# A two-layer decoder on one core: attention loads ordered by stack, batch-wide loads for the 224-key attentions, fewer columns under the window mask, and the residual's bias added one step ahead

**Profiler page.** How to read it: one execution, slowest core, us unless ns; L and a number is a source line. 1 busy time by engine, 2 the same in 40 slices (tenths; PEclk the granted TensorE clock), 3 DMA queues, 4 the chain that set the end, 5 groups by cost and what they waited for, 6 DMA issues and landing times. The chain is left out here.

```text
span 6747.6 us, 108860 instructions
## 1 busy us (share of the span) xinstructions
PE 5562.6 (82%) x32468; PEld 3883.4 (58%) x32468; DVE 2679.4 (40%) x5645; ACT 1902.4 (28%) x3796; POOL 1548.4 (23%) x2652
## 2 busy tenths in 40 slices
PE   9799565889739999976888799999998778965995
PEld 7566243555337777765556355555555766734774
DVE  1455443555211111124553356666655444721002
ACT  0354242343111011002341144444444222511110
POOL 1443232222230000012341122222222212522001
PEclk9899787888869999998869899999999889977998
DMA  3998364343222122124443455445553423523334
GB/s 104 247 266 217 121 192 116 96 105 95 85 69 95 66 92 88 63 91 126 113 115 115 108 120 121 117 115 118 120 121 93 127 82 91 136 78 114 142 141 144
DMA packets 746292, 804.06 MB, mean 119 GB/s; under 512 B 296220, under 2 KB 560928, under 8 KB 737952
## 3 DMA queue, kind: packets, MB, share of 16 engines
q1 hardware_dynamic: 665552, 608.29, 33.6%
q0 software_dynamic: 68832, 172.85, 8.9%
q10 hardware_dynamic: 11760, 21.11, 0.9%
HBM read 586.88 MB, written 214.91 MB: 119 GB/s over the span
## 5 line engine op out<-in xcount | busy, mean ns | idle before, releaser
L1486 DVE TENSOR_REDUCE rec_nmax<-rec_S 112x1 f32<-112x1024 f32 x512 | 627.1, 1225 | 550.3 <-PE rec_S L1375 550.3
L2407 PE MATMUL exp_ring<-exp_hT,exp_w 128*128 128x280 f32 x3072 | 731.8, 400 | 12.7 <-DVE exp_hT L2468 7.9
L2392 PE MATMUL exp_ring<-exp_xT,exp_w 128*128 128x280 f32 x3072 | 730.1, 400 | 4.5 <-DVE exp_o L2484 3.4
L2407 PEld LDWEIGHTS exp_ring<-exp_hT,exp_w 128*128 128x128 f32 x3072 | 581.2, 190 | 158.2 <-DVE exp_hT L2468 9.9
L2392 PEld LDWEIGHTS exp_ring<-exp_xT,exp_w 128*128 128x128 f32 x3072 | 583.8, 190 | 146.6 <-issue 4.5
L1446 ACT ACTIVATE rec_PT<-rec_ST 128x896 f32<-128x896 f32 x512 | 469.5, 917 | 556.8 <-PE rec_ST L1395 556.8
L1408 PE MATMUL rec_O<-rec_PT,rec_V 128*64 128x224 f32 x4096 | 516.4, 375 | 0.5 <-ACT rec_W L1456 0.5
L1394 PE MATMUL rec_ST<-rec_Q,rec_K 96*128 96x224 bf16 x2048 | 448.8, 265 | 0.0
L1395 PE MATMUL rec_ST<-rec_Q,rec_K 98*128 98x224 bf16 x2048 | 446.9, 264 | 0.0
L1375 PE MATMUL rec_S<-rec_K,rec_Q 96*112 96x512 bf16 x1024 | 341.3, 416 | 116.5 <-DMA rec_K<-scr_pk_h 110.4
L1486 DVE TENSOR_REDUCE xat_nmax<-xat_S 112x1 f32<-112x750 f32 x256 | 238.8, 933 | 301.9 <-PE xat_S L1375 300.6
(11 more groups left out here) (373 smaller groups left out, 9849.0 us busy)
## 6 DMA issues: line engine op xcount, KB each, us to landing
exp_w<-in_w SPq DMA_DIRECT2D x64, 1024.0 KB, 9.0
rec_K<-scr_pk_h SPq DMA_DIRECT2D x192, 256.0 KB, 4.6
exp_w<-in_fc SPq DMA_DIRECT2D x32, 1024.0 KB, 8.8
exp_w<-in_pj SPq DMA_DIRECT2D x32, 1024.0 KB, 13.0
rec_K<-scr_pk_m SPq DMA_DIRECT2D x128, 256.0 KB, 5.0
rec_rows<-scr_pv SPq DMA_DIRECT2D x64, 512.0 KB
xat_K<-scr_ck_h SPq DMA_DIRECT2D x96, 187.5 KB, 4.0
rec_K<-scr_pk_l SPq DMA_DIRECT2D x64, 256.0 KB, 6.0
```

The source lines that it names most:

```text
L1486: nc.vector.tensor_reduce(nmax[i][:, a:a + 1], S[:, :, 0:ncb], mybir.AxisListType.XY, ALU.max, negate=True).then_inc(max_done.sem, 1)
L2392: ins = nc.tensor.matmul(bank[:, :hc], w1s[:, c, f * 128:(f + 1) * 128], xT[:, c, s * hc:(s + 1) * hc], start=(c == 0), stop=(c == C - 1))
L2407: ins = nc.tensor.matmul(bank[:, :hc], w2s[:, f, c * 128:(c + 1) * 128], hT[:, f, s * hc:(s + 1) * hc], start=(f == 0), stop=(f == FC - 1))
```

**Timings so far.**

| what | before |
|---|---|
| median of 3 runs (lowest, highest) | 6769.41 us (6767.95, 6772.4) |
| profiled execution, its own time | 6750.41 us |
| its span on the page | 6747.6 us |
| PE (TensorE matmul) busy | 5562.6 us, 82% |
| DVE (VectorE) busy | 2679.4 us, 40% |
| ACT (ScalarE) busy | 1902.4 us, 28% |
| POOL (GpSimd) busy | 1548.4 us, 23% |
| granted TensorE clock, mean | 0.9 |

**Computes.**

```python
# softmax attention, per batch and head (layer 0 over 750 context tokens, layer 1 over
# its own 224 tokens, over 2 x 1024 past tokens, and over a window of 224 context tokens)
attn = softmax(q @ k.T * scale); out = attn @ v
# the window: query i sees keys i-64 .. i and no others
offsets = jnp.arange(-64, 1)[None, :]
idx = q_pos + offsets
scores = jnp.where((idx < 0) | (idx >= S_k), -jnp.inf, scores)
# after three of the attentions (post-norm residual)
x = _layernorm(x + (out @ Wo + bo))
```

**Modification.** In every attention the loads go by stack: K and Q of stack 0, then K and Q of stack 1, each stack with an event of its own. The scores wait for stack 0, the transposed scores for stack 1. The 224-key attentions hold two batches instead of one, load a batch of 16 heads with 13 transfers instead of 52 in four groups, and their loop runs 4 times over 16 pairs instead of 8 times over 8. With the window mask, the 112 queries of a tile are scored against 176 keys instead of 224, the transposed scores take 176 and 112 queries for the two key tiles instead of 224 each, and the value products skip the same columns. In the token stages GpSimd adds the bias for step s + 2 where it added that for step s + 1.

```diff
             def step(it, s, front, back):
-                if front and res is not None:
-                    add_bias(it, s + 1)
+                if front and res is not None and not (isinstance(it, int) and 2 * it + s + 2 >= steps):
+                    add_bias(it, s + 2)
...
 def long_attention(nc, stage, npast, nk, kt, q, k, v, out, consts, shared=False):
-        qk_loaded = [r.event(f"qk_loaded{u}", 16 * 12) for u in range(GB)]
+        qk_loaded = [[r.event(f"qk_loaded{u}{s}", 16 * 6) for s in range(2)] for u in range(GB)]
...
-                    for which, (src, dst, row) in enumerate(((q, Q[u], g), (k, K[u], gk))):
-                        order = ((0, 0, 1), (1, 0, 2)) if which == 0 else ((0, 1, 0), (1, 2, 0))
-                        for s in range(2):
+                    for s in range(2):
+                        for src, dst, row, order in ((k, K[u], gk, ((0, 1, 0), (1, 2, 0))), (q, Q[u], g, ((0, 0, 1), (1, 0, 2)))):
                             for j in range(3):
...
-                                             ).then_inc(qk_loaded[u].sem, 16)
+                                             ).then_inc(qk_loaded[u][s].sem, 16)
...
-                    e = qk_loaded[u]
+                    e = qk_loaded[u][0]
                     pe.wait_ge(e.sem, e.now(it, e.per + (e.per if n >= NP else 0)))
...
+                if n % 2 == 0 and j == 0:
+                    e = qk_loaded[u][1]
+                    pe.wait_ge(e.sem, e.now(it, e.per))
...
 def short_attention(nc, stage, q, k, v, out, consts, mask=None):
+    kw, qw = ((0, T), (0, T)), ((0, T), (0, T))
+    if mask is not None:
+        kw, qw = ((0, TP + 64), (TP - 64, TP + 64)), ((0, TP + 64), (TP, TP))
+    KW, at = kw[0][1], (0, qw[0][1])
+    QW = at[1] + qw[1][1]
+    vw = ((0, 0, T, True), (1, 0, T, False)) if mask is None else ((1, TP, T, True), (0, TP, TP + 64, False), (0, 0, TP, True))
+    GB = 2 * HG
     NP = 2 * GB
-    steps = B
+    steps = B // 2
...
-                                             part[bass.ds(g * 128, 128), :].rearrange("(h p) t -> p h t", p=32)
-                                             ).then_inc(qk_loaded[u].sem, 16)
-                    sp.wait_ge(v_made.sem, v_made.at(it, u - GB))
+                                             part[bass.ds((it * 2 + b) * D, D), :].rearrange("(h p) t -> p h t", p=32)
+                                             ).then_inc(qk_loaded[b][s].sem, 16)
+                    sp.wait_ge(v_made.sem, v_made.at(it, HG * b + HG - 1 - GB))
...
-                        dst = S[:, i, a * T:(a + 1) * T]
-                        ins = nc.tensor.matmul(dst, Q[u][0][0:96, h, a * TP:(a + 1) * TP], K[u][0][0:96, h, :], start=True, stop=mask is None)
+                        dst, keys = S[:, i, a * KW:(a + 1) * KW], slice(kw[a][0], kw[a][0] + KW)
+                        ins = nc.tensor.matmul(dst, Q[b][0][0:96, h, a * TP:(a + 1) * TP], K[b][0][0:96, h, keys], start=True, stop=mask is None)
...
-                        dst = ST[n % 2][:, i, t * T:(t + 1) * T]
+                        dst, cols = ST[n % 2][:, i, at[t]:at[t] + qw[t][1]], slice(qw[t][0], qw[t][0] + qw[t][1])
...
-                for t in range(nt):
+                for x, (t, lo, hi, begin) in enumerate(vw):
                     for i in range(2):
-                        ins = nc.tensor.matmul(O[64 * i:64 * i + 64, 0:T], V[u][:, t, 2 * (n % 2) + i, :], PT[n % 2][:, i, t, :],
-                                               start=(t == 0), stop=(t == nt - 1), skip_group_check=True)
+                        off = at[t] - qw[t][0]
+                        ins = nc.tensor.matmul(O[64 * i:64 * i + 64, lo:hi], V[u][:, t, 2 * (n % 2) + i, :], PT[n % 2][:, i, off + lo:off + hi],
+                                               start=begin, stop=(x == len(vw) - 1), skip_group_check=True)
...
-                nc.vector.tensor_reduce(nmax[w][:, :, :], S[:, :, 0:NA * T].rearrange("p i (a c) -> p i a c", a=NA), X, ALU.max,
+                nc.vector.tensor_reduce(nmax[w][:, :, :], S[:, :, 0:NA * KW].rearrange("p i (a c) -> p i a c", a=NA), X, ALU.max,
```

More of the change, by code:

```diff
@@ L322, in add_bias @@
                     nc.gpsimd.tensor_tensor(res_sb[w][:, i, :], res_sb[w][:, i, :], bz_sb[:, :], ALU.add).then_inc(res_ready.sem, 1)
+            if res is not None:
+                add_bias(0, 0)
             def step(it, s, front, back):
-                if front and res is not None:
-                    add_bias(it, s + 1)
+                if front and res is not None and not (isinstance(it, int) and 2 * it + s + 2 >= steps):
+                    add_bias(it, s + 2)
                 if front and chain:
@@ L1269, in _ @@
             sp.dma_start(ident[:, :], consts["ident"]).then_inc(fixed_loaded, 16)
-            for e in qk_loaded + v_loaded:
+            for e in sum(qk_loaded, []) + v_loaded:
                 sp.sem_inc(e.sem, e.per)
@@ L1531, in short_attention @@
     nk, kt, nt = T, TP, NA
-    GB = HG
+    kw, qw = ((0, T), (0, T)), ((0, T), (0, T))
[5 more added lines that the diff above has]
+    GB = 2 * HG
     NP = 2 * GB
-    steps = B
+    steps = B // 2
     with ExitStack() as ctx:
@@ L1538, in short_attention @@
         identb = r.sb("identb", [128, 128], BF16)
-        Q = [[r.sb(f"Q{u}{s}", [128, 4, T], BF16) for s in range(2)] for u in range(GB)]
-        K = [[r.sb(f"K{u}{s}", [128, 4, nk], BF16) for s in range(2)] for u in range(GB)]
-        rows = [r.sb(f"rows{u}", [kt, nt, 128]) for u in range(GB)]
+        Q = [[r.sb(f"Q{b}{s}", [128, H, T], BF16) for s in range(2)] for b in range(2)]
+        K = [[r.sb(f"K{b}{s}", [128, H, nk], BF16) for s in range(2)] for b in range(2)]
+        rows = [r.sb(f"rows{b}", [kt, HG * nt, 128]) for b in range(2)]
         V = [r.sb(f"V{u}", [kt, nt, 4, 64]) for u in range(GB)]
-        PT = [r.sb(f"PT{w}", [kt, 2, nt, T]) for w in range(2)]
+        PT = [r.sb(f"PT{w}", [kt, 2, QW]) for w in range(2)]
         nmax = [r.sb(f"nmax{w}", [TP, 2, NA]) for w in range(2)]
@@ L1559, in short_attention @@
         fixed_loaded, fixed_made, ones_set = r.sem("fixed_loaded"), r.sem("fixed_made"), r.sem("ones_set")
-        qk_loaded = [r.event(f"qk_loaded{u}", 16 * 12) for u in range(GB)]
-        v_loaded = [r.event(f"v_loaded{u}", 16) for u in range(GB)]
+        qk_loaded = [[r.event(f"qk_loaded{b}{s}", 16 * 6) for s in range(2)] for b in range(2)]
+        v_loaded = [r.event(f"v_loaded{b}", 16) for b in range(2)]
         v_made = Flow(r.sem("v_made"), 1, GB)
@@ L1589, in _ @@
                 sp.dma_start(maskT_f[:, :, :], mask[1]).then_inc(fixed_loaded, 16)
-            for e in qk_loaded + v_loaded:
+            for e in sum(qk_loaded, []) + v_loaded:
                 sp.sem_inc(e.sem, e.per)
[L1592 to L1595, removed]
+            with sp.Fori(0, steps) as it:
+                for b in range(2):
+                    sp.wait_ge(st_done.sem, st_done.at(it, 2 * HG * b + 2 * HG - 1 - NP))
                     sp.nop(nofuse=True)
-                    for which, (src, dst) in enumerate(((q, Q[u]), (k, K[u]))):
-                        order = ((0, 0, 1), (1, 0, 2)) if which == 0 else ((0, 1, 0), (1, 2, 0))
-                        for s in range(2):
+                    for s in range(2):
+                        for src, dst, order in ((k, K[b], ((0, 1, 0), (1, 2, 0))), (q, Q[b], ((0, 0, 1), (1, 0, 2)))):
                             for j in range(3):
@@ L1602, in _ @@
                                 sp.dma_start(dst[s][32 * j:32 * j + 32, :, :],
-                                             part[bass.ds(g * 128, 128), :].rearrange("(h p) t -> p h t", p=32)
-                                             ).then_inc(qk_loaded[u].sem, 16)
-                    sp.wait_ge(v_made.sem, v_made.at(it, u - GB))
+                                             part[bass.ds((it * 2 + b) * D, D), :].rearrange("(h p) t -> p h t", p=32)
+                                             ).then_inc(qk_loaded[b][s].sem, 16)
+                    sp.wait_ge(v_made.sem, v_made.at(it, HG * b + HG - 1 - GB))
                     sp.nop(nofuse=True)
-                    sp.dma_start(rows[u][:, :, :], v[bass.ds(g, 1), :, :].rearrange("o (t p) d -> p (o t) d", p=kt)
-                                 ).then_inc(v_loaded[u].sem, 16)
+                    sp.dma_start(rows[b][:, :, :], v[bass.ds((it * 2 + b) * HG, HG), :, :].rearrange("g (t p) d -> p (g t) d", p=kt)
+                                 ).then_inc(v_loaded[b].sem, 16)
         @block.gpsimd
         def _(pool):
+            for b in range(2):
+                pool.memset(K[b][1][96:98, :, :], 1.0).then_inc(ones_set, 1)
+                pool.wait_ge(ones_set, b + 1)
             for u in range(GB):
-                pool.memset(K[u][1][96:98, :, :], 1.0).then_inc(ones_set, 1)
-                pool.wait_ge(ones_set, 2 * u + 1)
                 pool.memset(V[u][:, :, :, HD:64], 1.0).then_inc(ones_set, 1)
-                pool.wait_ge(ones_set, 2 * u + 2)
```

(44 more changed lines are left out.)

**Estimate beforehand.** The prediction took TensorE as the pacing engine, stopping for loads and other engines. Terms of 165, 50, 40 and 5 us sum to 260, plus 20 for the clock, giving 6490 us, range 6415 to 6575.

**Outcome.** The edit saved 6.9% of the run time.

The kernel after takes 6311.28 us (median of 4 runs, 6285.89 to 6317.93) against 6770.9 us for the kernel before, timed beside it (4 runs): the ratio is 0.9314, with a 95% interval of 0.9288 to 0.934.

What follows compares the result with a forecast made beforehand.

Steps and rivals of the forecast that it cites:

- The stops in the long attentions: Long attentions rec and xat: scores wait for stack 0 alone, gaining 165 of 178.4 us of TensorE's load waits.
- The clock, the step that failed: Transposed-score matmuls in xat (291 ns against 265 in rec): fewer stops may raise the granted clock, 20 us added.
- The token stages: Token stages: bias add a step ahead cuts VectorE's 184.8 us wait, 62.0 us passed to TensorE; 50 us counted.
- The 224-key attentions: 224-key attentions: fewer columns under the mask save 40 us; whole-batch loads save net 5 us.
- The way to be slower: Doubled loop bodies stall instruction supply and bigger transfers delay stores, eating all the gain: 6790 us; slower had chance 0.03.

**Why the prediction was right in direction and too small in size.**

The main cause of the gain is that TensorE no longer stops for loads in the two long attentions, xat over 750 keys and rec over 1024, and so no longer works at half its clock after such stops. With their loads as before, Q first and one event for all twelve transfers of a group, the kernel took 6584 us instead of 6311: 273 us of the 460. Of the two halves of that edit the event per stack alone brings all of it (6310 us with the loads in their old order), and the new order alone brings 204 us (6380 us with the scores waiting for all twelve transfers).

- **The stops in the long attentions.** The prediction counted 165 of 178.4 us of TensorE's waits as gained, because the scores would wait for the six transfers of stack 0 alone, the stack that they read, some 5.5 us instead of 11. All 178.4 went. In the traces of rec the six had landed 6.3 us after the first issue, where all twelve had taken 11.9 (the prediction's 11 counts from the third transfer of Q, which was issued 0.9 us after the first). That stack 0 also goes first, which the prediction named as part of the reason, was not needed: in the old order its six landed after 8.4 us, and of all stops only 4.1 us were left, in xat.
- **The clock, the step that failed.** The prediction saw that the same matmul lasted 291 ns in one long attention and 265 in the other, and added 20 us for it. That is what these 26 ns come to on the 768 matmuls of that one line; the other matmuls of the stage ran at the same clock, and rec, taken as the measure, was slowed itself (262 ns in the kernel after). The two traces put the term at 113 us: TensorE's busy time fell by 71.3 us in xat and by 41.8 us in rec with the same matmuls, while the granted clock rose from 0.86 to 0.98 and from 0.96 to 0.99. After a stop of 2.3 us in xat the clock stood at its lower level, 1.2 GHz, for close to 7 us of full work; divided over the 28 stops there the loss is 2.5 us each, as much as the stop itself, and over the 62 of rec 0.7 us each. That the stop causes it was shown by filling it: with the old loads and useless matmuls ahead of the wait the clock came back to 0.99 and 1.00, and the kernel took 6478 us instead of 6584. The Trainium skill, page "TensorE: Matmul & The Clock Gate", section "HAM oscillation — how this bites in real kernels", describes such a loop, in which each wait for a transfer, some 3 to 5 us there, makes the next tile start throttled. The trace agrees in kind, with 0.50 in the pieces after the stop, and differs in two things: stops of 2.4 us on average were enough here, and not each did it (25 of 28 in xat, 21 of 62 in rec). Reading the granted clock of the two stretches ahead of the prediction would have given the size, by an estimate from the trace before: at 0.86, 564 us of busy time hold about 0.14 x 564 = 79 us that full speed gives back, at 0.96 and 1269 us about 51.
- **The token stages.** The bias add one step ahead was put at 50 us; with it put back the kernel took 6416 us, 105 more, and the three token stages with a residual were 103 us longer in its trace. This term was mis-sized too: it left out part of the waits and the clock. Besides the 62.0 us behind VectorE's addition, TensorE waited 22.0 us for other VectorE steps of the same stages; of all 84.0 us only 6.7 were left in the kernel after. TensorE's busy time also fell, by 11.7 us in the first of the three stages and by 12.1 us in the second.
- **The 224-key attentions.** 45 us were forecast (40 for the columns, 5 for the loads), and with the function of before the kernel took 6357 us, 46 more. The columns came out as forecast: by the traces the masked attention lost 37.6 us. That the sum agrees so closely is in part luck: the unmasked attention lost 21.6 us by the same traces, but with one and the same function it took between 178 and 220 us in different kernels, at clocks from 0.97 down to 0.73, so what the loads saved there is not shown.
- **The way to be slower.** The prediction's rival, that doubled loop bodies and larger transfers eat the gain, did not show: the masked attention, which holds both, became 37.6 us shorter.

Put back one at a time the three parts cost 273, 105 and 46 us, 424 together. The other 36 us of the 460 belong to no part by these runs; the runs of one kernel lie up to 56 us apart, and the unmasked attention alone differs by 42 us between kernels that treat it alike. So whether anything is behind the 36 us stays open, as does what sets the clock of that stage.

**What to carry to other kernels.**

Price a wait of TensorE with what comes after it: read the granted clock of the stretch, and where it is well below 1 although the engine is busy, count the lower speed after the stops together with the stops. Give each part of a load its own event and let each consumer wait for what it reads; this alone took away all but 4.1 of 178.4 us of stops, and a better order of the transfers added nothing that could be measured. To learn whether a low clock comes from stops, fill them with matmuls that nobody reads. Before a difference between two traces is put down to a change, look at how far the stage differs between kernels that hold the same code for it.

**What the runs showed of the hardware.**

- Stops of 1.2 us on average (xat, with the loads in the new order and the wait for all twelve) left the granted clock at 0.96, stops of 2.4 us at 0.86; stops of 0.5 us in rec left 0.99, stops of 1.8 us 0.96. With the stops of xat halved, TensorE's busy time there was 15.3 us above that of the kernel after, instead of 71.3.
- The clock did not fall after every stop: it fell after 25 of 28 stops of 2.4 us on average, 21 of 62 of 1.8 us, 8 of 30 of 1.2 us and none of 52 of 0.5 us.
- Useless matmuls made the kernel faster by 107 us where they filled stops of 2.4 and 1.8 us, and slower by 83 us where they were longer than the stops.
- The same attention code took 178 us at a granted clock of 0.97 in one kernel and 220 us at 0.73 in another, with 160 and 208 us of TensorE's busy time.
- Transfers of 56 KB landed 1.9 us after their issue when they went first, and 3.2 to 5.3 us after it when they went between and behind K's transfers of 256 and 188 KB (medians).
